# Two masked attentions of a decoder: scores of two units on row strips, values as weights on column quarters

## Chip, cores and metric

The kernel runs on one core of one Trainium2 chip. The metric is the device time of one launch in microseconds (us), here the median of the runs shown.

## What is computed

The reference is a two-layer decoder over x of shape 8 x 128 x 512 in float32. The layer parts that matter here are its two attentions.

```python
# first layer, self attention: 32 heads of 16 features
scores = einsum('bhqd,bhkd->bhqk', q, k) / sqrt(16)
attn = softmax(scores, axis=-1)
out = einsum('bhqk,bhkd->bhqd', attn, v)      # then out @ w_o.T
```

The second layer attends to a context of the same shape (8 x 128 x 512), with 16 groups of 4 heads of 8 features each, whose four members are mixed beforehand; scores, softmax and values are of the same form. Between them lie a linear attention, a feed-forward part with low-rank additions, a state-space mixer (the longest part of the time) and, at the end, a routed feed-forward part. All of these are in both kernels alike.

## The kernel before

The 8 sequences are done in four pairs (PAIRS). `attention0` and `attention1` (names with a_ and c_ in the trace) each run four rounds, one per pair; three in a hardware loop, the last written out. In a round the engines' programs run side by side and are held in order by semaphores. A `Ring` hands PSUM banks round: TensorE waits in `to_fill` until a bank has been freed, the reader in `to_read` until it has been filled.

A round has units: a unit is four heads of one sequence (NU = 16 units in `attention0`, 32 in `attention1`). For each unit, in this order:

- TensorE multiplies (line 531, 1954) the queries `qz`, which hold zeros in the rows of all other units, with the keys `km`, which hold four copies of the keys, each masked for one head: 128x512 scores in a bank of `ring_s` (two banks).
- VectorE takes the maximum per head (455, 1850) and subtracts it (457, 1852) into `shifted`.
- ScalarE takes the exponential into `probs` (390, 1767).
- TensorE transposes the four heads' probabilities (491, 1915) into a bank of `ring_a`; ScalarE copies it to `probsT` (387, 1764).
- TensorE takes each head's `probsT` as 128x128 weights and moves the values `va`, with a column of ones beside them, past it (547, 1970): 17 or 9 columns per head. The result has queries on partitions, the ones' column gives the sum of the probabilities.

The loop on TensorE is one unit per turn: score of unit i, transposes of unit i - 2, values of unit i - 3. For every quarter of a round `divide` on VectorE inverts the sums (442, 1836) and multiplies (443, 1837) into `attn`, in `attention1` with the features put back in their order.

After the units TensorE transposes the next pair's input (`enter_next`), multiplies it with the weights for keys, queries and values (`project_next`, all through `split_products`, line 222: three products of high and low parts), transposes `attn` for both sequences, and, once ScalarE (`high`) and VectorE (`low`) have split it into `oh` and `ol`, makes the output products with w_o. These use `ring_v`. ScalarE's `project` writes keys and queries out of PSUM; the queries go to `qz` in pieces of 64 rows (two per bank, line 373) or 32 rows (eight per bank, line 1754). GpSimd has a memset of `qz` and of the ones at the start of each block, and in `attention1` two additions of the output bias per round (line 1725). SP loads the next input once the input's split has freed its banks.

The prediction takes durations from other places as well: the state-space mixer multiplies 128 columns on the two halves of the array's columns by turns (line 1580, each half writes 64 partitions of a bank) and multiplies 27 rows on two row strips (line 1554); line 1546 are transposes over the full width.

```python
                            nc.tensor.matmul(bank[:, :].rearrange("p (h k) -> p h k", h=4),
                                             qz[:, r, e, j * P:(j + 1) * P], km[:, :, e, j * P:(j + 1) * P],
                                             start=True, stop=True).then_inc(ring_s.filled, 1)
```

Of the kernel before, what the change touches and what calls it, by code (L numbers as in the profile page):

```python
# [272 lines left out]
def attention0(nc, c, t, res, norm, x, w_attn, later):  # L273
# [5 lines left out]
    with ExitStack() as s:  # L279
# [16 lines left out]
        qz, kT = sb("qz", [P, 2, KT, 2 * P]), sb("kT", [P, KT, 2 * P])  # L296
        km = sb("km", [P, 4, KT, 2 * P])
        va = sb("va", [P, 2, H0, DK0 + 1])
        shifted, probs, probsT = sb("shifted", [P, 2, D]), sb("probs", [P, 2, D]), sb("probsT", [P, 2, D])
        peak = sb("peak", [P, 2, 4])  # L300
        rden = sb("rden", [P, H0 // 2])
        attn = sb("attn", [P, 2, D])
# [5 lines left out]
        x_hi, attn_hi, km_ready = sem("x_hi"), sem("attn_hi"), sem("km")  # L308
# [7 lines left out]
        ring_v = Ring(banks[6:8], sem("v_filled"), sem("v_freed"), pair("attn", "out"))  # L316
        LINKS = NU + 4

        def run(eng, enter, project, attend):
# [3 lines left out]
            attend(PAIRS - 1, lambda: None, lambda: None)  # L323

        with nc.Block() as block:
# [20 lines left out]
            @block.gpsimd  # L346
            def _(pool):
                nc.gpsimd.memset(qz[:, :, :, :], 0.0).then_inc(set_up, 1)
                nc.gpsimd.memset(va[:, :, :, DK0:], 1.0).then_inc(set_up, 1)

            @block.scalar
            def _(act):
# [10 lines left out]
                def project(it, n):  # L363
# [5 lines left out]
                    for half in range(2):  # L369
                        bank = ring_a.to_read(act, it, ("q", half))  # L370
                        for r in range(2):
                            rows = slice(64 * r, 64 * r + 64)
                            ins = nc.scalar.activation(
                                qz[rows, r, 2 * half:2 * half + 2, :].rearrange("p k n -> p (k n)"), bank[rows, :], ACT.Copy)
                        ins.then_inc(ring_a.freed, 1)
                    for j in range(2):
                        bank = ring_a.to_read(act, it, ("v", j))
                        nc.scalar.activation(va[:, j, :, 0:DK0], bank[:, :].rearrange("p (h d) -> p h d", d=DK0),
                                             ACT.Copy).then_inc(ring_a.freed, 1)

                def attend(it, enter_next, project_next):
                    for i in range(NU + 2):
                        if i >= 2:
                            n = i - 2
                            act.wait_ge(pv_done, nth(it, NU, n - 2, 2))
                            bank = ring_a.to_read(act, it, n)
                            nc.scalar.activation(probsT[:, n % 2], bank[:, :], ACT.Copy).then_inc(ring_a.freed, 1)
                        if i < NU:
                            ring_s.wait_taken(act, it, i)
                            nc.scalar.activation(probs[:, i % 2], shifted[:, i % 2], ACT.Exp, scale=DK0 ** -0.5)\  # L390
                                .then_inc(probs_ready, 1)
                    enter_next()
                    project_next()
                    for j in range(2):
                        high(oh, ring_v.to_read(act, it, ("attn", j)), j, attn_hi)
# [5 lines left out]
                act.wait_ge(set_up, 2)  # L401
# [4 lines left out]
            def _(dve):  # L406
                for ring in (ring_s, ring_o, ring_v):
                    dve.sem_inc(ring.freed, 2)
                dve.sem_inc(pv_done, 2)
# [25 lines left out]
                def attend(it, enter_next, project_next):  # L435
                    link = Chain(dve, chain, LINKS, it)

                    def divide(q):

                        dve.wait_ge(pv_done, nth(it, NU, 4 * q + 3, 2))  # L440
                        o = ring_o.tiles[q % 2][:, 0:16 * (DK0 + 1)].rearrange("p (h d) -> p h d", d=DK0 + 1)
                        link(nc.vector.reciprocal(rden[:, :], o[:, :, DK0]))
                        nc.vector.tensor_tensor(
# [1849 lines left out]
```

## Time and profile before

| | |
|---|---|
| runs shown | 2346.87, 2347.25, 2349.13 us, median 2347.25 |
| profiled execution, its own time | 2350.0 us |
| its span, first to last instruction | 2348.3 us, mean granted clock 0.972 |
| busy | TensorE 94%, VectorE 68%, ScalarE 51%, GpSimd 37% |
| first attention, four rounds | scores from 35.4 us, output products to about 267 us |
| second attention, four rounds | scores from 1897.5 us, output products to about 2276 us |

PE is TensorE's matmul, PEld its weight loads (which overlap PE), DVE is VectorE, ACT ScalarE, POOL GpSimd. A row of the timeline has the start, the time to the end of the last instruction merged into it, engine, line, operation, output and inputs, shape and count; in square brackets stands the idle time before it and what ended it. The duration of one matmul contains a pipeline's length, and the next one starts before it ends, so the pace is read from starts. A float32 matmul appears as two passes, each with a weight load of its own; a transpose and each product of `split_products` appear as one.

### The profile page before, as it was taken

How to read it: one execution, taken by the hardware profiler on the slowest of the kernel's cores; microseconds unless marked ns; L12 is line 12 of the kernel's file. 1: busy time of each engine (PE TensorE's matmuls, PEld its weight loads, DVE VectorE, ACT ScalarE, POOL GpSimd, SP SyncE). 2: the span in 40 equal slices, each digit the busy share in tenths (PEclk: the TensorE clock that was granted, in tenths of full speed). 3: DMA queues.
4: the chain of work that ended last, by engine and by line, in shares of the span. 5: the costliest groups of instructions: out<-in, count | busy, mean ns of one | idle time of the engine just before them, and what ended most of it. 6: DMA issues, size and time to landing. Idle time of an engine off the chain costs nothing. (4 is left out here: it accounts for less than half of the span.)

```text
span 2348.3 us, 40167 instructions
## 1 busy us (share of the span) xinstructions
PE 2218.0 (94%) x12992; PEld 1786.1 (76%) x12992; DVE 1599.1 (68%) x2358; ACT 1188.1 (51%) x1703; POOL 880.2 (37%) x583
## 2 busy tenths in 40 slices
PE   7999877999999999999999999999997799999987
PEld 6777666778878878878878877878876678777766
DVE  5445666886686686687687687687685665656567
ACT  4444423574574574574474475475473255545541
POOL 0000012484484484485385385385284100000001
PEclk9999888999999999999999999999998899999988
DMA  3000011111011011011011011011010200010000
GB/s 126 9 18 0 20 39 64 51 55 37 28 55 37 28 55 37 28 55 37 28 55 37 27 53 39 19 53 39 15 52 1 94 1 10 0 40 0 1 1 37
DMA packets 39422, 80.96 MB, mean 34 GB/s; under 512 B 8713, under 2 KB 10377, under 8 KB 39369
## 3 DMA queue, kind: packets, MB, share of 16 engines
q1 hardware_dynamic: 39288, 80.01, 10.1%
q8 instruction: 31, 0.51, 0.1%
q0 software_dynamic: 80, 0.26, 0.0%
q14 instruction: 23, 0.18, 0.0%
HBM read 77.37 MB, written 2.88 MB: 34 GB/s over the span
## 5 line engine op out<-in xcount | busy, mean ns | idle before, releaser
L1308 DVE SCALAR_TENSOR_TENSOR m_conv<-m_x,m_par,m_conv 128x508 f32<-128x508 f32 (+2 forms) x384 | 283.7, 739 | 26.0 <-ACT m_conv L1176 3.9
L1394 DVE TENSOR_TENSOR m_decay<-m_decay,m_cb 128x1024 f32<-128x1024 f32 x128 | 226.3, 1768 | 69.7 <-ACT m_decay L1252 69.7
L1149 POOL TENSOR_TENSOR m_yg<-m_yg,m_gate 128x512 f32 (+1 forms) x128 | 220.5, 1723 | 127.8 <-DVE m_yg L1413 86.0
L222 PE MATMUL m_x<-m_x_high,m_wih 128*128 128x512 f32 x512 | 221.0, 432 | 4.4 <-DVE m_conv L1308 4.4
L1422 DVE TENSOR_TENSOR m_ygl<-m_yg,m_ygh 128x512 fp32r<-128x512 f32 x128 | 88.9, 695 | 180.7 <-ACT m_ygh L1169 179.9
L1252 ACT ACTIVATE m_decay<-m_decay 128x1024 f32<-128x1024 f32 x128 | 135.9, 1062 | 144.6 <-DVE m_decay L1403 139.1
L1122 POOL TENSOR_TENSOR m_wil<-m_raw_in,m_wih 128x1024 fp32r<-128x1024 f32 x64 | 206.6, 3228 | 0.0
L222 PE MATMUL m_y<-m_woh,m_ygh 128*128 128x512 f32 x512 | 202.7, 396 | 2.0 <-DVE m_ygl L1422 1.4
L1169 ACT ACTIVATE m_ygh<-m_yg 128x512 fp32r<-128x512 f32 x128 | 80.5, 629 | 241.8 <-PE m_y L222 233.1
L222 PE MATMUL m_x<-m_x_high,m_wil 128*128 128x512 f32 x512 | 201.6, 394 | 0.0
L222 PE MATMUL m_x<-m_x_low,m_wih 128*128 128x512 f32 x512 | 200.2, 391 | 0.0
L222 PE MATMUL m_y<-m_wol,m_ygh 128*128 128x512 f32 x512 | 200.1, 391 | 0.0
L222 PE MATMUL m_y<-m_woh,m_ygl 128*128 128x512 f32 x512 | 200.1, 391 | 0.0
L222 PE MATMUL m_g<-m_x_high,m_wih 128*128 128x512 f32 x512 | 199.2, 389 | 0.0
L222 PE MATMUL m_g<-m_x_low,m_wih 128*128 128x512 f32 x512 | 199.2, 389 | 0.0
L222 PE MATMUL m_g<-m_x_high,m_wil 128*128 128x512 f32 x512 | 199.1, 389 | 0.0
L1155 POOL TENSOR_TENSOR m_squares<-m_squares,m_gate 128x512 f32<-128x512 f32 x128 | 166.1, 1298 | 10.0
L1403 DVE TENSOR_SCALAR m_decay<-m_d 128x1024 f32<-128x1024 f32 x128 | 155.6, 1216 | 5.6 <-DVE m_cb L1320 5.6
L1954 PE MATMUL c_bank<-c_km,c_qz 128*128 128x512 f32 x256 | 140.4, 632 | 2.7 <-DVE c_work L1852 2.5
L1152 POOL TENSOR_TENSOR m_gate<-m_yg 128x512 f32 (+1 forms) x128 | 133.4, 1042 | 18.9 <-POOL m_yg L1149 7.3
L791 POOL TENSOR_TENSOR res<-f_xs,f_bias 128x512 f32 (+1 forms) x8 | 12.7, 1586 | 337.6 <-DVE f_xs L210 337.6
L1122 POOL TENSOR_TENSOR m_ygl<-m_raw_bc,m_ygh 128x512 fp32r<-128x512 f32 x16 | 20.2, 1284 | 317.0 <-ACT m_ygh L1169 317.0
(369 smaller groups left out, 5396.2 us busy)
## 6 DMA issues: line engine op xcount, KB each, us to landing
m_raw_in<-in_w_chunks SPq DMA_DIRECT2D x64, 512.0 KB, 3.3
m_raw_out<-in_w_out SPq DMA_DIRECT2D x64, 256.0 KB, 3.5
a_raw<-in_w_attn SPq DMA_DIRECT2D x4, 1024.0 KB, 9.5
m_raw_bc<-in_w_bc SPq DMA_DIRECT2D x8, 512.0 KB, 4.5
a_xin<-in_x SPq DMA_DIRECT2D x4, 512.0 KB, 3.5
res<-in_x SPq DMA_DIRECT2D x1, 2048.0 KB, 17.5
l_cin<-in_ctx SPq DMA_DIRECT2D x8, 256.0 KB, 2.6
m_diff_s<-cs_parts SPq DMA_DIRECT2D x128, 6.0 KB
```

The lines of the kernel that those rows point to most:

```text
L222: ins = nc.tensor.matmul(out, a, b, start=first and k == 0 and m == 0, stop=last and k == n - 1 and m == 2)
L1122: nc.gpsimd.tensor_tensor(dst, src, high_part.bitcast(F32), ALU.subtract).then_inc(done, 1)
L1149: nc.gpsimd.tensor_tensor(y, y, gate[:, i, half], ALU.mult).then_inc(gated, 1)
L1152: nc.gpsimd.tensor_tensor(gate[:, i, half], y, y, ALU.mult).then_inc(squared, 1)
L1155: nc.gpsimd.tensor_tensor(sums, sums, gate[:, i, half], ALU.add).then_inc(summed, 1)
L1169: nc.scalar.activation(dst, src, ACT.Copy, scale=scale).then_inc(done, 1)
L1252: nc.scalar.activation(decay[:, half], decay[:, half], ACT.Exp).then_inc(decayed, 1)
L1308: ins = nc.vector.scalar_tensor_tensor(out=acc[:, :, d:], in0=bank[:, :, :P - d], scalar=taps(TAPS - 1 - d), in1=acc[:, :, d:], op0=ALU.mu ...
L1394: nc.vector.tensor_tensor(decay[:, half], decay[:, half], cb[:, 4 * half:4 * half + 4, :].rearrange("p b l -> p (b l)").unsqueeze(1) .to_b ...
L1403: nc.vector.tensor_scalar(decay[:, half].rearrange("p h n -> p (h n)"), bank[:, :], 0.0, None, ALU.min).then_inc(ring_d.freed, 1)
L1422: nc.vector.tensor_tensor(ygl[m][:, :, :], yg[:, 4 * m:4 * m + 4, b * P:(b + 1) * P], ygh[m][:, :, :].bitcast(F32), ALU.subtract).then_inc ...
L1954: nc.tensor.matmul(bank[:, :].rearrange("p (h k) -> p h k", h=M1), qz[:, r, e, j * P:(j + 1) * P], km[:, :, e, j * P:(j + 1) * P], start=T ...
```

## The change

Both attentions are changed in the same way.

- `qz` becomes `qT`, without zeros. Two units' scores are multiplied one after the other from two row strips of `qT` and `km` (64 rows each in `attention0`; 32 each, two strips apart through TURN, in `attention1`), into two banks. `ring_s` has four banks and takes over the output products; `ring_v` is gone.
- The values become weights: `va` has 32 columns per head, its features in their places and zeros in the others', and `member` has ones in the same places. Each is multiplied with the transposed probabilities (128 columns) on a quarter of the array's columns; heads with the same quarter add up in PSUM. The output has features on partitions, 256 columns of values and 256 columns of sums in a bank. `probsT` has four buffers (eight in `attention1`).
- A turn of TensorE's loop is two units: both scores, transposes of one unit, a value product (`values`, 16 matmuls), transposes of the other unit.
- For every quarter of a round ScalarE copies the values' half of the bank (`copy_sums`), VectorE inverts the other half (`invert`), GpSimd multiplies and splits into `oh` and `ol` (`divide_and_split`). The transposes of `attn`, `high` and `low` for it are gone.

The core of the diff, for `attention0` (in `attention1` the same with its own strips, and two value products for every four units):

```diff
-        ring_s = Ring(banks[0:2], sem("s_filled"), sem("s_freed"), list(range(NU)) + pair("x"), pair("x"))
-        ring_o = Ring(banks[2:4], pv_done, sem("o_freed"), range(4))
+        SPARE, SKIPPED = 2, 2
+        ring_s = Ring(banks[0:4], sem("s_filled"), sem("s_freed"), list(range(NU)) + pair("x", "out"),
+                      list(range(SPARE)) + pair("x"))
+        ring_o = Ring(banks[6:8], pv_done, sem("o_freed"), range(4))
...
+        def divide_and_split(pool, it, q):
+
+            j, part = q // 2, slice(2 * (q % 2), 2 * (q % 2) + 2)
+            toks = slice(j * P, (j + 1) * P)
+            pool.wait_ge(ring_o.freed, nth(it, 4, q, 2))
+            pool.wait_ge(o_lo, nth(it, 4, q - 1, 2))
...
+            nc.gpsimd.tensor_tensor(attn[:, :], sums[:, q % 2, 0:2 * P], den, ALU.mult).then_inc(divided, 1)
...
+            nc.gpsimd.tensor_copy(oh[:, part, toks], src).then_inc(divided, 1)
...
+            nc.gpsimd.tensor_tensor(ol[:, part, toks], src, oh[:, part, toks].bitcast(F32), ALU.subtract).then_inc(o_lo, 1)
...
+                    def copy_sums(q):
+                        act.wait_ge(pv_done, nth(it, PRODUCTS, PRODUCTS // 4 * (q + 1) - 1, GIVEN))
+                        act.wait_ge(o_lo, nth(it, 4, q - 2, 2))
...
+                        nc.scalar.activation(sums[:, q % 2, 0:2 * P], ring_o.tiles[q % 2][:, 0:2 * P], ACT.Copy).then_inc(copied, 1)
...
+                    def invert(q):
+                        dve.wait_ge(copied, nth(it, 4, q))
+                        carry(dve)
+                        nc.vector.reciprocal(sums[:, q % 2, 2 * P:], ring_o.tiles[q % 2][:, 2 * P:]).then_inc(ring_o.freed, 1)
...
-                        if i % 4 == 2 and i > 4:
-                            divide(i // 4 - 1)
+                        if i % 4 == 2 and i >= 10:
+                            invert(i // 4 - 2)
+                    invert(2)
                     enter_next()
-                    divide(3)
+                    invert(3)
...
+                    def scores(i):
+                        j, u = divmod(i, 8)
+                        e, r = divmod(u, 2)
+                        rows, toks = slice(64 * r, 64 * r + 64), slice(j * P, (j + 1) * P)
+                        nc.tensor.matmul(ring_s.value(it, i)[1][:, :].rearrange("p (h k) -> p h k", h=4),
+                                         qT[rows, e, toks], km[rows, :, e, toks], start=True, stop=True)\
+                            .then_inc(ring_s.filled, 1)
...
+                    def values(p):
+
+                        j, e = divmod(p, KT)
+                        if p % 2 == 0:
+                            ring_o.to_fill(pe, it, p // 2)
+                        bank = ring_o.tiles[p // 2 % 2]
+                        ring_a.wait_taken(pe, it, 2 * p + 1)
+                        for m in range(2):
+                            for kind in range(2):
+                                for strip in range(4):
+                                    r, h = strip // 2, 2 * (strip % 2) + m
+                                    place = kind * 2 * P + (e % 2) * P
+                                    ins = nc.tensor.matmul(
+                                        bank[32 * strip:32 * strip + 32, place:place + P],
+                                        member[:, m] if kind else va[:, j, 8 * e + 4 * r + h],
+                                        probsT[:, (2 * p + r) % DEEP, h * P:(h + 1) * P],
+                                        start=p % 2 == 0 and m == 0 and kind == 0, stop=True, skip_group_check=True)
+                        ins.then_inc(pv_done, 1)
+
+                    for k in range(NU // 2 + LAG):
+                        i = 2 * k
                         if i < NU:
...
+                            ring_s.to_fill(pe, it, i + 1)
+                            scores(i)
+                            scores(i + 1)
+                        if 2 <= i <= NU:
+                            turn(i - 2)
+                        if k >= LAG:
+                            values(k - LAG)
+                        if 2 <= i <= NU:
+                            turn(i - 1)
+                        if i == NU:
                             enter_next()
...
-                    for j in range(2):
-                        ring_o.wait_taken(pe, it, 2 * j + 1)
-                        transposes(attn[:, j], ring_v, it, ("attn", j))
                     pe.wait_ge(w_lo, 4)
                     for j in range(2):
-                        ring_v.wait_taken(pe, it, ("attn", j))
-                        bank = ring_v.to_fill(pe, it, ("out", j))
+                        pe.wait_ge(o_lo, nth(it, 4, 2 * j + 1, 2))
+                        bank = ring_s.to_fill(pe, it, ("out", j))
```

In `attention1` GpSimd's two bias additions (`project_next`) stand after the second `divide_and_split` of a round.

## Rows read from the trace of the kernel before

**Rows 1.** Page, part 1: busy time, share of the span and instructions of TensorE.

```profile
PE 2218.0 (94%) x12992; PEld 1786.1 (76%) x12992; DVE 1599.1 (68%) x2358; ACT 1188.1 (51%) x1703; POOL 880.2 (37%) x583
```

**Rows 2.** Windows, one pass over the units of each attention; busy us and instructions.

```profile
core 0: us, PE busy (x) PEld busy (x) DVE busy (x) ACT busy (x) POOL busy (x), PEclk, DMA share, GB/s
97.20:131.50 34.30, 33.55 (x209) 24.74 (x209) 24.29 (x39) 18.71 (x31) 0.00 (x0) 1.00 0.00 0
1996.70:2066.10 69.40, 68.65 (x434) 51.39 (x433) 47.59 (x73) 38.35 (x63) 2.58 (x2) 1.00 0.00 0
```

**Rows 3.** Timeline of TensorE, one unit of the first attention and the next one's start.

```profile
43.94 1.10 PE L531 MATMUL a_bank<-a_km,a_qz 128*128 128x512 f32 x2
44.88 0.60 PE L491 MATMUL a_bank<-ident,a_probs 128*128 128x128 f32 x4
45.32 0.96 PE L547 MATMUL a_bank<-a_va,a_probsT 128*128 128x17 f32 x8
46.13 0.68 PE L531 MATMUL a_bank<-a_km,a_qz 128*128 128x512 f32 x1
```

**Rows 4.** Timeline of VectorE at the first round's start; between them line 457.

```profile
36.56 0.69 DVE L455 TENSOR_REDUCE a_peak<-a_bank 128x4 f32<-128x512 f32 x1 [9.75 <-PE a_bank L531]
...
37.99 0.68 DVE L455 TENSOR_REDUCE a_peak<-a_bank 128x4 f32<-128x512 f32 x1
...
39.40 0.68 DVE L455 TENSOR_REDUCE a_peak<-a_bank 128x4 f32<-128x512 f32 x1
```

**Rows 5.** Timeline of TensorE in the state-space mixer.

```profile
1005.34 1.97 PE L1580 MATMUL m_y<-m_decay,m_xdt 128*64 128x128 f32 x32
1007.24 0.39 PE L1554 MATMUL m_d<-m_diff_l,m_diff_s 27*128 27x512 bf16 x2
1007.56 0.50 PE L222 MATMUL m_x<-m_x_high,m_wih 128*128 128x512 f32 x1
1007.90 0.39 PE L222 MATMUL m_x<-m_x_low,m_wih 128*128 128x512 f32 x1
1008.13 0.39 PE L222 MATMUL m_x<-m_x_high,m_wil 128*128 128x512 f32 x1
1008.36 0.60 PE L1546 MATMUL m_y<-ident,m_xs 128*128 128x128 f32 x4
```

**Rows 6.** The same timeline asked for 1005.30 to 1005.36 alone: passes started by then.

```profile
1005.34 0.33 PE L1580 MATMUL m_y<-m_decay,m_xdt 128*64 128x128 f32 x2
```

**Rows 7.** Groups of VectorE instructions by line: count, busy us, mean ns of one.

```profile
L443 DVE TENSOR_TENSOR a_attn<-a_bank,a_rden 128x256 f32<-128x256 f32 x16 | 6.8, 424 | 0.6
L442 DVE RECIPROCAL a_rden<-a_bank 128x16 f32<-128x16 f32 x16 | 4.0, 250 | 4.2 <-PE a_bank L547 4.2
...
L1837 DVE TENSOR_TENSOR c_work<-c_bank,c_rden 128x256 f32<-128x256 f32 x16 | 9.9, 622 | 0.5
L1836 DVE RECIPROCAL c_rden<-c_bank 128x32 f32<-128x32 f32 x16 | 5.6, 350 | 4.3 <-PE c_bank L1970 4.3
```

**Rows 8.** Groups of ScalarE instructions in the second attention, 1895 to 2280 us.

```profile
L1767 ACT ACTIVATE c_work<-c_work 128x512 f32<-128x512 f32 x128 | 80.7, 631 | 90.1 <-DVE c_work L1852 90.1
L1764 ACT ACTIVATE c_work<-c_bank 128x512 f32<-128x512 f32 x128 | 76.2, 595 | 53.5 <-PE c_bank L1915 53.5
...
L1746 ACT ACTIVATE c_kT<-c_bank,c_bias_kq 128x256 f32<-128x256 f32 x12 | 5.0, 471 | 18.3 <-PE c_bank L222 18.3
```

**Rows 9.** Groups of GpSimd instructions: the bias additions of the second attention.

```profile
L1725 POOL TENSOR_TENSOR res<-c_xin,c_bias_o 128x512 f32 x6 | 7.7, 1309 | 265.2 <-DVE c_xin L210 265.2
```

**Rows 10.** Timeline of TensorE around a pass of the second attention.

```profile
2068.21 1.25 PE L1915 MATMUL c_bank<-ident,c_cin 128*128 128x128 f32 x8 [1.10 <-DVE c_xl L1801]
...
2088.18 1.03 PE L1915 MATMUL c_bank<-ident,c_work 128*128 128x128 f32 x8
2090.28 0.47 PE L222 MATMUL c_bank<-c_wh_o,c_oh 128*128 128x512 f32 x1 [1.06 <-DVE c_ol L1801]
```

**Rows 11.** Windows at the end of the second attention: no more scores, then output products.

```profile
2261.80:2266.80 5.00, 4.94 (x45) 4.66 (x44) 1.54 (x4) 2.33 (x5) 0.00 (x0) 1.00 0.00 0
2267.00:2276.00 9.00, 8.65 (x27) 6.87 (x28) 2.37 (x4) 0.97 (x2) 0.00 (x0) 0.63 0.00 0
```

More of the change, by code:

```diff
@@ L1683, in attention1 @@
-        ring_o = Ring(banks[2:4], pv_done, sem("o_freed"), range(4))
+        SPARE, SKIPPED = 2, 6
+        ring_s = Ring(banks[0:4], sem("s_filled"), sem("s_freed"), list(range(NU)) + pair("x", "c", "v", "out"),
+                      list(range(SPARE)) + pair("x", "c", "v"))
+        ring_o = Ring(banks[6:8], pv_done, sem("o_freed"), range(4))
+        divided, copied, o_lo = sem("divided"), sem("copied"), sem("o_lo")
+        STEPS = 2
+        PRODUCTS, LAG, DEEP, GIVEN = NU // 2, 3, 8, 4
@@ L1781, in _ @@
                 act.wait_ge(fold_freed, FOLDS + 2)
-                act.wait_ge(set_up, 2)
+                act.wait_ge(set_up, 3)
                 project(None, 0)
@@ new lines, in scores @@
+                    def scores(i):
+                        j, u = divmod(i, H1)
+                        e, r = u // CH1, TURN.index(u % CH1)
+                        rows, toks = slice(EH * r, EH * r + EH), slice(j * P, (j + 1) * P)
+                        nc.tensor.matmul(ring_s.value(it, i)[1][:, :].rearrange("p (h k) -> p h k", h=M1),
+                                         qT[rows, e, toks], km[rows, :, e, toks], start=True, stop=True)\
+                            .then_inc(ring_s.filled, 1)
@@ new lines, in turn, with values @@
+                    def turn(n):
+                        pe.wait_ge(probs_ready, nth(it, NU, n, 2))
+                        transposes(probs[:, n % 2], ring_a, it, n)
+                    def values(p):
+                        quad, half = divmod(p, 2)
+                        j, e = divmod(quad, KT)
+                        if p % 4 == 0:
+                            ring_o.to_fill(pe, it, p // 4)
+                        bank = ring_o.tiles[p // 4 % 2]
+                        ring_a.wait_taken(pe, it, 4 * quad + 3)
+                        for m in (2 * half, 2 * half + 1):
+                            for kind in range(2):
+                                for r in range(CH1):
+                                    place = kind * 2 * P + (e % 2) * P
+                                    ins = nc.tensor.matmul(
+                                        bank[EH * r:EH * r + EH, place:place + P],
+                                        member[:, m] if kind else va[:, j, e * CH1 + r, m],
+                                        probsT[:, (4 * quad + TURN[r]) % DEEP, m * P:(m + 1) * P],
+                                        start=p % 4 == 0 and m == 0 and kind == 0, stop=True, skip_group_check=True)
+                        ins.then_inc(pv_done, 1)
@@ new lines, in attend @@
+                    for k in range(NU // 2 + LAG):
+                        i = 2 * k
+                        if i < NU:
+                            ring_s.to_fill(pe, it, i + 1)
+                            scores(i)
+                            scores(i + 1)
+                        if 2 <= i <= NU:
+                            turn(i - 2)
+                        if k >= LAG:
+                            values(k - LAG)
+                        if 2 <= i <= NU:
+                            turn(i - 1)
+                        if i == NU:
+                            enter_next()
```

288 lines of the change are left out of this document (137 added, 151 removed).

## The prediction

> **What bounds the kernel now.** I read the page first. TensorE is busy for 94% of the span [rows 1], so the question for each stage is whether TensorE waits for anything in it. The two masked attentions each make four rounds, and one round's pass over its units takes 34.3 us in the first attention (16 units) and 69.4 us in the second (32 units); TensorE is busy for all but 0.75 us of either, VectorE for 71% and 69%, ScalarE for some 55%, GpSimd for hardly any, at the full granted clock [rows 2]. The timeline of TensorE shows what one unit is made of: the score matmul (two passes of 512 columns) takes 0.94 us, four transposes 0.44, eight narrow value passes 0.81, and the next unit's score follows at once: 2.19 us [rows 3]. Both attentions have this period (34.3 / 16 and 69.4 / 32 give 2.14 and 2.17). TensorE is the bound, and VectorE the next: where it is not kept waiting, at the start of a round, a unit costs it 1.42 us (maximum and subtraction) [rows 4].
>
> **The change, part by part.** A loop of the new order does two units: scores of both, four transposes, a value product for two older units, four transposes. Before, two units took 4.38 us.
>
> Nothing in these two stages is placed on strips today, so I take what strips give from the state-space stage. There 32 passes of 128 columns, on the two halves of the columns by turns, take 1.97 us with the last one's 0.27: (1.97 - 0.27) / 31 = 0.055 us each. Transposes of 128 columns over the full width take (0.60 - 0.27) / 3 = 0.11. Two halves run side by side. Two matmuls of 27 rows on different row strips take 0.39 us together, the length of one. So row strips overlap too [rows 5].
>
> *Scores.* Each unit used half (first attention) or a quarter (second) of the rows beside zeros; now two units go on two row strips into two banks. Bounds: 2 passes x 0.43 = 0.86 us side by side, 1.72 one after the other. I take 0.86, the nearest row being the pair of row strips [rows 5].
>
> *Values.* Before: 16 passes per two units, each short but with a load of 128 weight columns, 1.62 us. Now 16 matmuls, so 32 passes, of 128 columns, each on a quarter of the columns. Bounds: four side by side 32 x 0.11 / 4 = 0.88; two at a time, as the halves show, 1.75; none, 3.5. I take 0.88: quarters differ from halves only in number, and the halves show that the engine can start a pass on free columns while another runs.
>
> *Switching.* From the two row strips to a full-width matmul the start moves by 0.32 us where streaming (512 columns) takes about 0.22, and that first matmul takes 0.34 to the next instead of 0.23 [rows 5]: 0.1 us for the change of shape and 0.11 for a weight load that nothing hides. A loop has four changes. I add 0.2 to the scores, 0.2 to each set of transposes and 0.13 (fewer columns to load) to the values. Bounds: nothing, if the waits of the loop cover them, to 0.73.
> The Trainium skill, TensorEngine Tiling (Array Packing), Key Properties, says that a change of tiling mode drains the engine; the 0.1 us in [rows 5] agrees, and this rule speaks against the change. Leaving the drain out of the sum would make the loop 0.4 us shorter.
>
> *The loop on TensorE:* 1.06 + 0.64 + 1.01 + 0.64 = 3.35 us for two units, against 4.38.
>
> *VectorE.* Two units still cost it 2.83 us [rows 4]. Its four divisions per round (0.25 + 0.42 or 0.35 + 0.62 us) turn into four reciprocals of 128x256. Rows exist for 16 and 32 elements, 250 and 350 ns: 6.25 ns per element gives 0.35 + 224 x 0.00625 = 1.75 us; the lower bound is 0.42, an ordinary operation on 128x256 [rows 7]. I take 1.75. Two of the four fall inside the pass. A pair's scores arrive every 3.35 us and VectorE needs 2.83; the second unit's exponential is then ready at 3.7 us and TensorE asks for it at 5.0, so 1.3 of the 1.75 is covered: 0.45 us each, 0.9 per pass. If the cover goes, the eight passes pay 3.5 each. The reciprocal waits for ScalarE's copy of the bank; queued behind it is the next unit's maximum, but the copy is issued two units or more earlier. The third stands after the last subtraction, while the last exponential, transposes and input transposes run (about 2.5 us), the fourth under the projections.
>
> *ScalarE* gets four copies of 128x256 per round, 0.47 us each; they stand in its queue ahead of a transposed-probabilities copy, and wait for a value product that is two loops old. It loses two splits per round, and in the second attention 12 of 16 query copies. With 0.63 and 0.6 per unit and half a copy it stays below 2.9 us per two units [rows 8]: no cost. *GpSimd* gets three operations of 128x256 per reciprocal, half of 1.31 us each, about 2 us of a quarter (four units, 6.7 us) of the first attention's pass [rows 9]: no cost under the projections. In the second attention its two bias additions stand behind the second of these; VectorE wants them only after the output products, over 15 us later. The memsets stay about as large as they were, at each block's start, under the weight work. No DMA moves; SP's load still waits for the input split.
>
> *One pass.* From the first score to the last transposes: 1.06, then 0.1 and 2.83 on VectorE, 0.73 for the exponential, 0.5 for the transposes: 5.2 us; then 7 (or 15) loops of 3.35 and 0.9. First attention 29.5 (before 34.3: -4.8), second 56.4 (before 69.4: -13.0).
>
> *Around the pass.* The attention output no longer has to be transposed and split by TensorE, ScalarE and VectorE: from 2088.18 to 2090.28 TensorE does 0.9 us of transposes and waits 1.06 [rows 10]. That is 2.1 us in each of six rounds (the first attention has the same shape); in the last rounds GpSimd's chain of the last quarter lies beside the first output product, and I take -2 for each. With four score banks the transposes of the context start at once instead of after a wait of 1.10 [rows 10]: -1.3 with its restart, three times.
>
> *Sum:* 4 x (4.8 + 13.0) + 6 x 2.1 + 2 x 2 + 3 x 1.3 = 91.7 us. The profiled execution took 2350.0, giving 2258.3; the median of the runs, 2347.25, lies 2.75 below it, so 2256.
>
> **The rivals.**
> *Two at a time* (quarters get no more than halves do). Values 1.88, loop 4.23; passes 34.8 (+0.5) and 68.7 (-0.7); with the 20.5 around the passes the gain is 21: 2326. For it: no row shows four. Against: nothing in [rows 5] looks like a limit of two.
>
> *Strict order, ending slower.* Each fp32 matmul is two passes on the same strip, one behind the other in the program. If a later matmul may not start before an earlier one's second pass, a pair of scores takes 3 x 0.43 = 1.29 and the values 17 x 0.11 = 1.87; loop 1.49 + 1.28 + 2.0 = 4.77, passes 39.0 (+4.7) and 77.2 (+7.8): 4 x 12.5 - 20.5 = 29.5 slower, 2377. It decides from a loop above 4.5 us on. For it: 0.055 per pass over a long series of halves comes out the same in that order. Against: at the series' start two passes lie in a window that ends at 1005.36, 0.02 us after the first [rows 6]; in strict order the second would start 0.11 later.
> The Trainium skill, TensorE: Matmul & The Clock Gate, Part 3: Packing small matmuls — row/col tiling, says that matmuls start and end strictly in program order, which would give this case, 2377. Row 6 speaks against it for passes on different strips, so I leave it one chance in ten.
>
> *VectorE bound.* If the waits hide the switching, TensorE needs 2.62 per loop and VectorE sets it: 1.1 + 16 x 1.42 + 3.5 + 1.3 = 28.6 and 51.3; 4 x (5.7 + 18.1) + 20.5 = 116: 2231.
>
> *Not side by side at all, or half clock.* With no overlap the loop is 1.92 + 1.28 + 3.6 = 6.8: 4 x (19 + 39) - 20 = 210 slower, 2557. The clock is of that order: it fell to a mean of 0.63 just after 5 us in which TensorE did only transposes and narrow value passes, busy throughout [rows 11]; the new loop has streams of scores and values in every 3.35 us, so I hold it unlikely.
>
> **How the numbers follow.** Forecast (2235 to 2290, with the switching partly hidden, or values a third over their bound) 0.56; two at a time 0.17; VectorE bound 0.11; strict order 0.10; no overlap or half clock 0.04; gain eaten by a wait I have not seen, no change, 0.02. A measurement of this kernel can tell 0.2% (4.7 us) from nothing. Faster 0.56 + 0.17 + 0.11 = 0.84, same 0.02, slower 0.14. The range takes in the forecast, VectorE bound with shorter reciprocals (2215) and two at a time with some more waiting (2335).
>
> **What would show it.** Period of two units on TensorE near 3.35 us in both attentions; two score passes starting together, the pair 0.9 us long; a value product of 32 passes in about 1 us (1.75 or more: a rival); 0.1 us between strips and full width; reciprocals of 128x256 near 1.75 us; no transposes of the attention output and no wait of 1 us ahead of the output products. I am wrong if the loop is above 4.3 us, if VectorE has no idle time in the passes, or if the granted clock is below 1 there.

## The result and the profile after

The changed kernel takes 2265.73 us (median of 4 runs, 2264.56 to 2266.61) against 2347.06 for the kernel before: a ratio of 0.9652, with a 95% interval of 0.9635 to 0.9669. That is 81 us less, where 91 were forecast. The profiled execution took 2266.61 us, its span 2264.9 (before 2350.0 and 2348.3). The sections between and behind the attentions kept their times within 1 us (from the linear attention's first matmul to the second attention's first it takes 1588.6 us before and 1589.0 after), so the difference lies in the two stages that were rewritten: about 25 us less in the first attention (27.5 forecast) and about 60 in the second (64.2 forecast).

The page, part 1, and the windows of one pass of each attention, from the first scores to the last transposes of its units, answer to [rows 1, 2]; the last line is the first pass of the second attention.

```profile
PE 2117.0 (93%) x14464; PEld 1656.3 (73%) x14464; DVE 1609.7 (71%) x2310; ACT 1150.6 (51%) x1663; POOL 938.6 (41%) x681
...
core 0: us, PE busy (x) PEld busy (x) DVE busy (x) ACT busy (x) POOL busy (x), PEclk, DMA share, GB/s
91.29:119.85 28.56, 25.19 (x321) 14.89 (x321) 24.91 (x35) 18.60 (x34) 3.71 (x6) 1.00 0.00 0
1956.50:2012.85 56.35, 52.91 (x640) 31.30 (x641) 48.63 (x70) 37.47 (x66) 6.16 (x8) 0.94 0.01 2
1871.60:1930.50 58.90, 55.72 (x650) 32.91 (x650) 49.12 (x70) 38.19 (x68) 6.81 (x9) 0.91 0.01 2
```

A pass over the units went from 34.3 to 28.56 us and from 69.4 to 56.35 or 58.90. TensorE now has some 3.4 us in a pass in which it isn't busy (0.75 before), VectorE is busy for 83 to 87% of it (about 70% before), and in the second attention the granted clock is no longer 1.00. Most of the time saved was saved where that was forecast, in the loop. This is TensorE's timeline over one loop of two units, in the second attention, and answers to [rows 3]:

```profile
1899.85 1.13 PE L2042 MATMUL c_bank<-c_km,c_qT 32*128 32x512 f32 x4
1900.91 0.66 PE L2004 MATMUL c_bank<-ident,c_work 128*128 128x128 f32 x4
1901.50 0.43 PE L2062 MATMUL c_bank<-c_work,c_va 128*32 128x128 f32 x8
1901.74 0.40 PE L2062 MATMUL c_bank<-c_work,c_member 128*32 128x128 f32 x8
1901.96 0.40 PE L2062 MATMUL c_bank<-c_work,c_va 128*32 128x128 f32 x8
1902.18 0.40 PE L2062 MATMUL c_bank<-c_work,c_member 128*32 128x128 f32 x8
1902.51 0.66 PE L2004 MATMUL c_bank<-ident,c_work 128*128 128x128 f32 x4
1903.10 0.70 PE L2042 MATMUL c_bank<-c_km,c_qT 32*128 32x512 f32 x2
```

Read by the starts: scores 1900.91 - 1899.85 = 1.06 us, a set of transposes 0.59, values 1.01, transposes 0.59; the next loop starts 3.25 us after this one. Before, two units took 4.38. Eight value passes leave in 0.22 us, four times the pace of transposes (four in 0.44 us, [rows 3]). The same timeline asked for 1899.84 to 1899.87 alone shows two score passes started within those 0.03 us:

```profile
1899.85 0.70 PE L2042 MATMUL c_bank<-c_km,c_qT 32*128 32x512 f32 x2
```

The groups of VectorE show the new reciprocals (L477, L1926); they answer to [rows 7]:

```profile
L1926 DVE RECIPROCAL c_sums<-c_bank 128x256 f32<-128x256 f32 x16 | 28.0, 1751 | 5.1 <-ACT c_sums L1846 5.1
L477 DVE RECIPROCAL a_sums<-a_bank 128x256 f32<-128x256 f32 x16 | 28.0, 1750 | 6.6 <-ACT a_sums L414 6.6
```

What was not forecast stands at the start of the second attention's passes. TensorE's timeline, then windows there (PEclk is the granted clock as a share of 2.4 GHz):

```profile
2039.61 2.09 PE L2042 MATMUL c_bank<-c_km,c_qT 32*128 32x512 f32 x8
2042.97 0.65 PE L2004 MATMUL c_bank<-ident,c_work 128*128 128x128 f32 x4 [1.27 <-ACT c_work L1856]
2044.22 1.01 PE L2004 MATMUL c_bank<-ident,c_work 128*128 128x128 f32 x4 [0.60 <-ACT c_work L1856]
2045.17 2.07 PE L2042 MATMUL c_bank<-c_km,c_qT 32*128 32x512 f32 x4
2047.17 1.97 PE L2004 MATMUL c_bank<-ident,c_work 128*128 128x128 f32 x8
```

```profile
2042.00:2044.00 2.00, 0.65 (x4) 0.42 (x4) 1.97 (x4) 1.09 (x2) 0.00 (x0) 1.00 0.00 0
2044.00:2046.00 2.00, 1.78 (x6) 1.12 (x8) 1.93 (x4) 1.77 (x4) 0.00 (x0) 0.59 0.00 0
2046.00:2048.00 2.00, 2.00 (x8) 0.83 (x5) 0.85 (x3) 0.63 (x1) 0.00 (x0) 0.50 0.00 0
...
2054.00:2056.00 2.00, 2.00 (x13) 1.07 (x10) 0.00 (x0) 1.04 (x2) 0.00 (x0) 0.85 0.00 0
```

TensorE waits 1.27 and 0.60 us for the first two exponentials; then the clock is at its lower level, 0.50 (1.2 GHz), and a pair of scores takes 2.0 us instead of 1.06, a set of transposes 0.95 instead of 0.59. TensorE is busy throughout (2.00 of 2.00), so the waits and the busy share alone don't show it; the clock column does. It happens in all four passes of the second attention, for 7 to 10 us each, and in the first attention in its first pass alone, for 3.4 us. From one pair of scores to the next, the second to fourth loops of the four passes take 3.65 5.97 3.69, then 3.21 5.26 3.24, then 3.90 5.79 3.25, then 4.29 5.97 3.32 us, where a steady loop takes 3.25. Before, the clock was 1.00 in such a window [rows 2].

At the end of the second attention the clock went the other way. The last output products ran at a mean of 0.63 before [rows 11] and run at 1.00 now; in TensorE's timeline, twelve of the steps from one product to the next took 0.43 us before and take 0.23 now, some 2.4 us in all. The window over them after the change:

```profile
2185.20:2192.30 7.10, 6.10 (x24) 4.36 (x24) 2.31 (x2) 0.00 (x0) 1.86 (x3) 1.00 0.01 2
```

### The profile page after: what moved, and what is told of

It is laid out like the page before. It is cut to its first block and busy times, and to the rows that moved or that the text cites. A ratio compares the mean times of both kernels' runs of the same rounds, so it can differ in the third digit from the quotient of the medians.

```text
span 2264.9 us, 43039 instructions
## 1 busy us (share of the span) xinstructions
PE 2117.0 (93%) x14464; PEld 1656.3 (73%) x14464; DVE 1609.7 (71%) x2310; ACT 1150.6 (51%) x1663; POOL 938.6 (41%) x681
## 5 line engine op out<-in xcount | busy, mean ns | idle before, releaser
L1761 POOL TENSOR_TENSOR c_attn<-c_sums 128x256 f32<-128x256 f32 x16 | 11.6, 727 | 310.2 <-DVE c_sums L1926 310.2
L1632 PE MATMUL m_y<-m_decay,m_xdt 128*64 128x128 f32 x2048 | 127.1, 277 | 5.0 <-DVE m_decay L1446 5.0
```

The costliest lines, as they stand in the source:

```text
L1632: ins = nc.tensor.matmul(bank[h * HD:(h + 1) * HD, cols], xdt[:, half, b, h * HD:(h + 1) * HD], decay[:, half, h, cols], start=True, stop= ...
```

## The experiments

Twelve kernels, each the changed kernel with one edit (the ninth and tenth with several). The times are medians; the ratio is to the kernel before, measured beside it; the changed kernel itself stands at 2265.73 and 0.9652. Beside the changed kernel the kernel before took 2347.06 us, beside the twelve 2348.36 to 2349.20, so a difference of one or two us between two rows is not to be read from the medians.

```
run                            us       ratio   interval
scores apart                 2387.08   1.0154   1.0137-1.0171
values strip by strip        2379.00   1.0124   1.0108-1.0141
four more on one quarter     2310.20   0.9834   0.9818-0.9851
turns together, last         2272.80   0.9675   0.9659-0.9691
fillers at a pass's start    2252.32   0.9591   0.9575-0.9607
normalization later          2264.55   0.9642   0.9626-0.9658
copy for the reciprocal      2249.25   0.9577   0.9561-0.9593
turns together, first        2292.05   0.9762   0.9746-0.9778
fillers + normalization      2251.65   0.9581   0.9568-0.9594
the same + third reciprocal  2248.82   0.9565   0.9552-0.9578
fillers in the wait alone    2254.52   0.9592   0.9576-0.9609
fillers in the gaps alone    2255.46   0.9602   0.9586-0.9618
```

**Do the two score products run side by side?** A turn (four transposes) is put between them.

```diff
     scores(i)
-    scores(i + 1)
 if 2 <= i <= NU:
     turn(i - 2)
+if i < NU:
+    scores(i + 1)
```

> The two score products of a pair are issued apart, with a turn between them, so that no second score product can run beside the first; nothing else changes. Theory (the pair runs side by side on its row strips, 1.06 us for two where one alone takes 0.86 and a shape change 0.2): a loop goes from 3.25 to 3.25 + 0.86 + 0.2 for one more change of shape = 4.3 us; about 80 of the 96 loops are paced by TensorE, so +75 to +90 us, some 2340 to 2355 us, the time of before. Rival (the score products do not overlap, or what they gain is hidden behind VectorE's 2.84 us of two units anyway): the loop stays under 3.5 us and the time within 20 us of 2266.

TensorE's timeline of one loop, and a window over the start of its first pass of the second attention:

```profile
1966.26 1.12 PE L2043 MATMUL c_bank<-c_km,c_qT 32*128 32x512 f32 x2
1967.32 0.66 PE L2005 MATMUL c_bank<-ident,c_work 128*128 128x128 f32 x4
1967.90 1.12 PE L2043 MATMUL c_bank<-c_km,c_qT 32*128 32x512 f32 x2
...
1970.55 0.69 PE L2043 MATMUL c_bank<-c_km,c_qT 32*128 32x512 f32 x1
```

```profile
1898.00:1948.00 50.00, 48.88 (x257) 26.88 (x260) 22.95 (x33) 15.88 (x30) 0.00 (x0) 0.69 0.00 1
```

One score product takes 1.06 us with its change of shape (1967.32 - 1966.26), as long as two did; the loop is 1970.55 - 1966.26 = 4.29, as expected. In the changed kernel's order they do run side by side. The time missed its forecast, though: 121 us more, not 75 to 90. A round of the first attention that keeps its clock costs 5.2 us more and a pass of the second 14 loops of 1.04, some 14; together 4 x 5.2 + 4 x 14 = 77; the other 40 or so fit the lower clock, which lasts longer here: a mean of 0.69 over 50 us, and 0.943 over the whole run against 0.963. No run prices that part by itself.

**How far does TensorE look for a free quarter?** The same value products, all of one quarter ahead of those of the next.

```diff
-for m in (2 * half, 2 * half + 1):
-    for kind in range(2):
-        for r in range(CH1):
+for r in range(CH1):
+    for m in (2 * half, 2 * half + 1):
+        for kind in range(2):
```

> The sixteen value products of a loop in another order: all four of one column quarter, then all four of the next. Same products, same results. Theory A (a product waits only for its own quarter, however far back in the order it stands): values stay at 1.01 us, loop 3.25, time within 5 us of 2266. Theory B (TensorE takes the products in order and sets one beside another only where neighbours in the order lie on different quarters, the strict-order rival of the prediction): four times 0.85 us less the overlap at three seams, 0.1 to 0.2 each, so values near 3.0 us, loop 5.2 and some 160 to 190 us more, about 2430 to 2455 us. In between, if it looks a few products ahead: values between 1.0 and 3.0.

The values of one loop in TensorE's timeline (x counts passes, two to a product):

```profile
1962.40 0.41 PE L2062 MATMUL c_bank<-c_work,c_va 128*32 128x128 f32 x2
1962.64 0.38 PE L2062 MATMUL c_bank<-c_work,c_member 128*32 128x128 f32 x2
1962.86 0.41 PE L2062 MATMUL c_bank<-c_work,c_va 128*32 128x128 f32 x4
1963.08 0.41 PE L2062 MATMUL c_bank<-c_work,c_member 128*32 128x128 f32 x4
...
1964.48 0.38 PE L2062 MATMUL c_bank<-c_work,c_member 128*32 128x128 f32 x2
1964.79 0.66 PE L2004 MATMUL c_bank<-ident,c_work 128*128 128x128 f32 x4
```

Values take 1964.79 - 1962.40 = 2.39 us, the loop 4.62: between A and B, nearer to B. Sixteen products go in ten steps of 0.22 us: one at a time in the first two and the last two, two at a time in the six between. That is the count one gets if each quarter starts when the one ahead of it has two products left, the running one and one that waits. So a product may pass one that waits for another quarter, and the rows show no more than that; program order decides whether four quarters are ever busy at once.

**Is a quarter's own queue what sets the values' time?**

```diff
-bank[EH * r:EH * r + EH, place:place + P],
+bank[EH * (r if kind or m % 2 == 0 else 0):EH * (r if kind or m % 2 == 0 else 0) + EH, place:place + P],
```

> Of the sixteen value products of a loop the four with the odd member's values (the even head's in the first attention) all write quarter 0, so the numerators of three quarters are left without them and those of quarter 0 get all; the other twelve stay on their quarters. Theory (a quarter takes one product at a time, 0.21 us, and four quarters run at once): quarter 0 now has 3 + 4 products, 7 x 0.213 = 1.49 + 0.13 = 1.62 us for values instead of 1.01; loop 3.25 to about 3.87, at some 80 loops +45 to +55 us, about 2311 to 2321 us. Rival (the values' time is set by issue, weight loads or the copies of the turned scores and not by the quarters): loop within 0.15 of 3.25, time within 12 us of 2266.

```profile
1922.06 0.43 PE L2062 MATMUL c_bank<-c_work,c_va 128*32 128x128 f32 x8
...
1922.52 0.93 PE L2062 MATMUL c_bank<-c_work,c_va 128*32 128x128 f32 x7
1923.18 0.31 PE L2062 MATMUL c_bank<-c_work,c_member 128*32 128x128 f32 x3
...
1923.71 0.66 PE L2004 MATMUL c_bank<-ident,c_work 128*128 128x128 f32 x4
```

In this timeline of TensorE values take 1.65 us (1.62 expected) and the stretch with the four products on one quarter takes 0.66 instead of 0.22 before the next kind begins. The loop is 3.88 (3.87 expected), the time 44 us more (45 to 55 expected). A quarter takes one product at a time, and four quarters four.

**Fewer changes of shape, turns last.**

```diff
-if 2 <= i <= NU:
-    turn(i - 2)
 if k >= LAG:
     values(k - LAG)
 if 2 <= i <= NU:
+    turn(i - 2)
     turn(i - 1)
```

> Loop order scores, values, turn, turn instead of scores, turn, values, turn: the same products with three changes of shape instead of four, and the turns later in the loop, so more slack for the exponentials. Theory (a change of shape costs about 0.1 to 0.2 us and TensorE paces the loop): loop 3.25 to 3.05 to 3.15, over some 80 loops 8 to 16 us less, less where VectorE's 1.75 us reciprocal comes (it has 2.84 us of its own in a loop): 2252 to 2262 us. Rival (a turn issued later holds up the copies and so the next loop's values, or VectorE paces the loop already): no gain or a loss, 2264 or more.

TensorE's timeline, one loop of the second attention and one of the first:

```profile
1979.60 0.43 PE L2061 MATMUL c_bank<-c_work,c_va 128*32 128x128 f32 x8 [0.20 <-ACT c_work L1852]
...
172.12 0.43 PE L585 MATMUL a_bank<-a_probsT,a_va 128*32 128x128 f32 x8 [0.47 <-ACT a_probsT L421]
```

Loops without a wait take 3.09: one change of shape less is worth 0.16 us, the theory's size. But the rival has the outcome, 7 us slower. Values now follow the copies of the turned scores by scores alone, and wait for ScalarE: every second loop of the second attention takes 3.36, the loops of the first 3.36 to 3.63.

**Fewer changes of shape, turns first.** Order scores, turn, turn, values.

> Loop order scores, turn, turn, values: three changes of shape as in the run with the turns last (loop 3.09 where nothing waited), but the copies of the turned scores have the whole value stage ahead of the next loop. Theory: TensorE's 3.09 and no wait for the copies, unless the second exponential is late: scores end at 0, VectorE has two units of 1.38 and ScalarE 0.63 for the exponential, so probabilities at about 3.4 to 3.6, and the second turn comes at 3.09 + 0.5 = 3.6: the loop is 3.1 to 3.3. At 80 loops 0 to 12 us less than 2266. Rival (the chain scores, VectorE, ScalarE, turn closes the loop when its slack goes): loop over 3.4, time 2275 to 2300.

```profile
2091.48 0.65 PE L2003 MATMUL c_bank<-ident,c_work 128*128 128x128 f32 x4 [2.41 <-ACT c_work L1855]
2092.06 0.66 PE L2061 MATMUL c_bank<-c_work,c_va 128*32 128x128 f32 x8
2092.49 0.66 PE L2061 MATMUL c_bank<-c_work,c_member 128*32 128x128 f32 x8
```

The steady loops are as the theory has them, 3.09 and 3.19. Where a reciprocal comes, TensorE's timeline shows a wait of 2.41 us for the second exponential (the normalization stands there too), and behind it value passes at half pace (0.43 us from row to row, not 0.22): the clock has fallen. Such loops take 4.7 to 6.9 us, and the time is 26 us more. The slack that the turn behind the values gives was covering the reciprocals.

**Clock or waits at the start of a pass?**

```diff
+def filler(n):
+    bank = ring_o.to_fill(pe, it, 0)
+    for x in range(n):
+        nc.tensor.matmul(bank[:, 0:P], t["ident"][:, :], t["ident"][:, :],
+                         start=True, stop=True, skip_group_check=True)
...
 scores(i + 1)
+if k == 1:
+    filler(5)
...
 if k >= LAG:
     values(k - LAG)
+elif k >= 1:
+    filler(3)
```

> In the second attention, eleven 128x128 products of the identity by itself (0.21 us each) at the start of every pass, into a bank that the first value product overwrites: five behind the second pair of scores and three in each of the two places where the loop later has its value products and now has none. Nothing of the output changes. Theory (the first loops of a pass are slow because the granted clock falls to 0.50 there, and it falls because TensorE has too little to do ahead of it): the clock stays at 1.00, the first four loops go from 5.20 3.65 5.97 3.69 to about 5.20 3.25 3.25 3.25, 2.0 to 3.9 us less in each of four passes, 13 in all: about 2253 us, 2250 to 2258. Rival (the first loops are slow because they wait for VectorE and ScalarE to fill the pipeline; the clock only follows): the fillers are extra work, time 2264 to 2272.

TensorE's timeline of a pass's start, and a window there:

```profile
2033.14 1.38 PE L2053 MATMUL c_bank<-ident 128*128 128x128 f32 x10
2034.49 0.65 PE L2004 MATMUL c_bank<-ident,c_work 128*128 128x128 f32 x4
2034.97 0.83 PE L2053 MATMUL c_bank<-ident 128*128 128x128 f32 x6
2035.73 0.66 PE L2004 MATMUL c_bank<-ident,c_work 128*128 128x128 f32 x4
2036.32 1.13 PE L2042 MATMUL c_bank<-c_km,c_qT 32*128 32x512 f32 x4
```

```profile
2025.00:2045.00 20.00, 20.00 (x162) 13.39 (x160) 14.38 (x22) 8.73 (x16) 0.00 (x0) 1.00 0.01 2
```

Products that compute nothing make the kernel 13.4 us faster, the sum that was expected. Pairs of scores now start 5.20, 2.75, 3.24, 3.24 us apart in three passes (5.20, then 3.83 three times, in the last), and the clock is 1.00 in each. What the start took beyond the 5.20 us to the second pair was the clock, but for one thing: the loops of 3.83 in the last pass are there at full clock too (see the gathers below).

**Which of the two fillers?** The edits leave out one `filler` call each.

> Only the five fillers that stand behind the second pair of scores, where TensorE otherwise waits 1.27 us for the first exponential; the six in the later gaps are gone. Theory (the wait is what brings the clock down): the clock stays at 1.00 and the time is that of the full filler, 2252, 2250 to 2255. Rival (the loops without value products bring it down, wait or not): it falls as before, 2262 to 2267.

> Only the six fillers in the two places where the loop later has its value products; the first wait of 1.27 us stays empty. Theory (the first wait brings the clock down): it falls as before and the fillers cost up to 1.3 us a pass at half clock, 2262 to 2270. Rival (the loops without value products bring it down): the clock stays at 1.00, 2250 to 2256.

The window of the last pass in the first of them:

```profile
2107.00:2130.00 23.00, 20.88 (x113) 12.05 (x111) 17.06 (x27) 7.97 (x14) 0.00 (x0) 0.82 0.00 1
```

Neither reading wins. Each half gives most of the gain, 11.2 and 10.3 us. With the wait filled the clock stays up in three passes and falls in the last (loops of 5.74 and 5.47); with the gaps filled it falls in three passes but comes back sooner (a mean of 0.91 over 20 us, the first loop 6.5). So neither explains the fall by itself: with one of them filled it comes in fewer passes or lasts less long, and with both filled it stays away from all four passes of this profile.

**What do the reciprocals cost, and whom do they meet?**

```diff
-nc.vector.reciprocal(sums[:, q % 2, 2 * P:], ring_o.tiles[q % 2][:, 2 * P:]).then_inc(ring_o.freed, 1)
+nc.vector.tensor_copy(sums[:, q % 2, 2 * P:], ring_o.tiles[q % 2][:, 2 * P:]).then_inc(ring_o.freed, 1)
```

> A copy in place of each of the 32 reciprocals of 128x256, so the output is left undivided (it is multiplied by the sums). It prices the reciprocal where it stands. Theory: in the loops each stalls TensorE by 0.33 us (1.24 where the normalization meets it), 0.33 x 12 + 0.9 x 3 = 6.7 us; the two at the end of a pass lie beside the next pass's projections except in the two last passes, where they stand in the chain, some 1.4 us each less: about 3 to 6 us more. In all 7 to 13 us less, 2253 to 2259. Rival (VectorE's reciprocals bound the passes, 32 x 1.4 us of work): 25 to 45 us less, 2221 to 2241.

VectorE's groups in that run, and where TensorE waits near a reciprocal in the changed kernel (timeline, end of a pass of the first attention):

```profile
L477 DVE COPY a_sums<-a_bank 128x256 f32<-128x256 f32 x16 | 6.7, 420 | 8.6 <-ACT a_sums L414 8.2
L1926 DVE COPY c_sums<-c_bank 128x256 f32<-128x256 f32 x16 | 6.7, 419 | 6.5 <-ACT c_sums L1846 6.5
```

```profile
117.50 0.42 PE L585 MATMUL a_bank<-a_probsT,a_va 128*32 128x128 f32 x8 [0.35 <-DVE a_sums L477]
...
119.36 0.66 PE L526 MATMUL a_bank<-ident,a_probs 128*128 128x128 f32 x4 [0.78 <-ACT a_probs L424]
```

16.5 us less, above the 7 to 13 expected and well under the rival's 25 to 45. In the loops a reciprocal costs 0.33 (3.57 against 3.25), as the theory had it, and all loops of 3.57 and 4.48 together give the theory's 6.7 us. The second one of the first attention costs more, since no scores follow that would give VectorE slack: its 1.75 us show as waits of 0.35 and 0.78, some 4.5 us in four passes. The third holds up the split of the next pass's input in the first attention: the wait for it there is 1.3 us, and 0.7 with the copy, in three rounds; in the second attention that wait is 0.2 either way. In the last rounds TensorE waits for GpSimd's split ahead of the last output products, 1.8 and 0.9 us, and with the copies 0.5 and nothing. By these readings 6.7 + 4.5 + 1.8 + 2.2 = 15.2 us, of 15.5 between the two spans, though the slow starts of the passes are not quite alike in the two.

> The normalization of the next pass's input, two VectorE instructions of 0.5 us, four units later in the second attention's loop, so that it no longer meets the first reciprocal. Theory (VectorE has 0.4 us to spare in a loop of 3.25, and 1.0 + 1.75 us together stall TensorE by 1.24, the reciprocal alone by 0.33): the loop of 4.48 in three of four passes goes to 3.57 and another to at most 3.9: 0.3 to 0.9 less in three passes, 1 to 2.7 us in all. Rival (VectorE's work is the bound over the pass and only moves): no change, within 0.5 us.

The edit moves the normalization from unit `NU // 2` to `NU // 2 + 4`. The loop of 4.48 goes to 3.57 in all three passes and no other steady loop grows, so the theory holds; of the 2.7 us that this makes, 1.2 show in the medians (2.3 in the ratios), beside slow starts that vary from run to run by about as much.

**A faster version.** The fillers and the later normalization, and then the third reciprocal behind the split.

```diff
-invert(2)
 enter_next()
+invert(2)
```

> The fillers at the start of the second attention's passes and the later normalization together. Theory (both act on other loops, so their gains add): the clock stays at 1.00, so each pass starts 5.20 2.75 3.24 3.24, and 4.48 goes to 3.57 in three passes: 2252.3 - 2.7 = 2249.6 us, 2248 to 2251. Rival (the later normalization costs a loop elsewhere, which falls of the clock hid when it was moved alone): 2252 or more.

> As the run beside it, and the third reciprocal of a pass is put behind the split of the next pass's input on VectorE instead of ahead of it, in both attentions. Theory (the first projection of the next pass waits 1.3 us for the split, which stands behind that reciprocal, and 0.7 us where a copy takes its place): 0.6 us less in each of six rounds, and a little less where the projections reach the sums later: 2 to 5 us less than the run beside it, 2245 to 2248. Rival (the reciprocal moved back delays the masked keys or the output products by as much): within 1.5 us of the run beside it, or slower.

TensorE's waits from 85 to 250 us, the first of the two runs and then the second (us in total, times, longest):

```profile
PE a_bank L222 <- DVE a_xl L455: 2.6, 2, 1.3
```

```profile
PE a_bank L222 <- DVE a_xl L455: 1.4, 2, 0.7
```

In the profile the first pair adds up as forecast (steady loops 3.25, the one with the reciprocal 3.57, starts at full clock), but the time, 2251.65, gives only 0.7 of the 2.7 us over the fillers alone; the runs of either spread over 2.4 to 3.4 us, so the size stays open. The third edit halves the wait, as expected, but in the first attention alone: there the stretch from a pass's last scores to the next pass is 0.6 us shorter in three rounds, 1.8 us. In the second attention the wait for the split was 0.2 us and stays so, and that stretch keeps its 32.2 us; 0.6 in each of six rounds was wrong. The median is 2.8 us less (2 to 5 expected), at 2248.82, outside the 2245 to 2248 named, and the runs of the two overlap (2249.42 to 2251.80, 2245.41 to 2250.12), so from the times that gain is unclear. The last version has the lowest median of those that leave nothing out: 0.9565 of the kernel before, some 17 us under the changed kernel.

## Why the prediction was right, and where it missed

- **What bounds it, and the loop.** TensorE and its loop were the right place: 4.38 to 3.25 us for two units, where 3.35 was forecast. By terms: scores 1.06 (1.06), transposes 0.59 (0.64), values 1.01 (1.01). The run with the scores apart and the one with more on one quarter each moved the loop by the size that side by side asks for.
- **The changes of shape.** 0.73 per loop was added for four of them; 0.63 was found (0.20 on the scores, 0.15 on each set of transposes, 0.13 on the values), and the run with the turns last prices one at 0.16. The Trainium skill, TensorEngine Tiling (Array Packing), Key Properties, has the engine drain at a change of tiling mode; the 0.16 us agrees with a cost of that kind, and may include weight loads that nothing hides.
- **Two at a time** fell with the values at 1.01 us. **Strict order** fell for the order that the kernel uses. The Trainium skill, TensorE: Matmul & The Clock Gate, Part 3: Packing small matmuls — row/col tiling, has matmuls start and end strictly in program order. By that the strip-by-strip run could set only neighbours at its three seams side by side; six steps of it hold two products each, so a product did start ahead of an earlier one. The order matters all the same: strip by strip the kernel is slower than before (1.0124).
- **VectorE bound.** Its 2.83 us per two units did not become the bound of steady loops, but there is little left: the orders that lose the slack pay at once, and VectorE does set the loop where it has more to do, at the reciprocals and the gathers below.
- **The reciprocal** took 1.75 us as forecast. The stall did not: two in the pass at 0.45 each were forecast, 0.9 per pass or 7 us, and the copy in its place gives 16.5. In the loop it is 0.33. The step that failed is giving the first attention's second one the slack of a loop with scores (it costs 0.35 + 0.78 in each of four passes) and taking the third one as covered (0.6 in each of three rounds of the first attention; in the second it is covered). The meeting with the normalization (4.48 instead of 3.57, three times) was not looked for.
- **The passes and around them.** 28.56 against a forecast of 29.5; 56.35 and 58.90 against 56.4. The second attention's is near only because faster loops and the slow clock offset each other. No wait of 1 us ahead of the output products was named as a sign; that holds in the rounds that another one follows, while in the last round of the first attention TensorE waits 1.83 us there for GpSimd's split.
- **The clock.** This is the step that missed most. Half clock was a rival of 0.04 only as a state of the whole loop, and dismissed because the new loop has streams in every 3.35 us. The steady loop bears that out; the start of a pass, where there are no value products yet and TensorE waits, was put down as 5.2 us and nothing after it. It costs 13.4 us by the filler run, more than the whole shortfall. The prediction itself named a granted clock below 1 in the passes as a sign of being wrong, and in the second attention's it is 0.91 to 0.94: the time came out near the forecast because the loop, the larger term, was right.
- **The gathers.** In the last round of the first attention VectorE also gathers the norm's statistics in the loop. Its groups of that stretch:

```profile
L194 DVE BATCH_NORM_STATS2 norm_stats<-res 128x6 f32<-128x512 f32 x5 | 3.4, 684 | 0.0
```

  VectorE has no idle time there, and three loops take 3.83 instead of 3.24, 1.8 us that the sum left out. The same gathers stand in the last round of the second attention, where the filler run, at full clock, shows three loops of 3.83: another 1.8. No run moves them.

The balance in the spans: 91.7 us forecast, 83.4 found, so 8.3 short. Loops 0.1 faster than forecast give 88 x 0.1 = 8.8 back, and the last output products at full clock 2.4, which no step of the prediction had: that part is luck. The clock takes 13.4 in the second attention and 1.6 in the first's first pass, the normalization 2.7, the gathers 3.6. Those make 10.1 short, so 1.8 us came back elsewhere, and with it whatever the reciprocals cost beyond their 7; where was not taken apart.

## What to carry to other kernels

Small products on different row or column strips do overlap, but fully only in an order that deals them round the strips (values in 1.01 us, strip by strip 2.39); in that order a quarter's own queue is the bound. When such a change frees TensorE, look at the stretches where the pipeline fills and at the clock's column there, since an engine that reads 100% busy can be at half pace; a few products of no use in those places can pay. And in a loop whose engines are near balance, as here, slack between a product and its use can be worth more than a change of shape: count what each long VectorE operation is covered by before moving anything.

## What was not expected of the hardware

- The granted clock fell to 0.50 for 7 to 10 us after TensorE had waited 1.27 and 0.60 us among loops of scores and transposes alone; with either stretch filled it fell in fewer passes or for less long, with both in none of the second attention's.
- Of products on the same quarter, one may wait while later ones on another quarter start; sixteen products, four to a quarter in a row, took ten steps of 0.22 us, not four and not sixteen.
